# Output projection of the latent phase as three fp32r products of high and low parts, in place of one f32 product

**Profiler page.** One profiled execution on the slowest core, in us unless ns is written; L12 is line 12 of the kernel. 1 busy time (PEld: TensorE's weight loads), 2 busy tenths in 40 slices (PEclk: granted clock), 3 DMA queues, 4 the chain that ended last, 5 costly groups with the idle time before them and its releaser, 6 DMA issues.

```text
span 2779.9 us, 97808 instructions
## 1 busy us (share of the span) xinstructions
PE 2633.9 (95%) x45088; PEld 1642.9 (59%) x45088; DVE 1592.3 (57%) x2930; ACT 912.8 (33%) x1805; POOL 126.6 (5%) x177
## 2 busy tenths in 40 slices
PE   3999999999989999989999999999999999899998
PEld 1556566656645555556666666666666666466565
DVE  5566666666655554556666656665666666444443
ACT  2333333333333333322333233322222222244443
POOL 0000000000001111100000000000000000000000
PEclk9999999999999999999999999999999999999999
DMA  3021011110133333210100000001000100121211
GB/s 116 33 68 42 26 46 45 42 42 27 42 91 105 121 99 124 72 39 17 43 17 21 17 28 17 32 17 32 17 32 17 32 17 17 43 73 62 73 43 54
DMA packets 68535, 131.97 MB, mean 47 GB/s; under 512 B 6944, under 2 KB 10528, under 8 KB 67872
## 3 DMA queue, kind: packets, MB, share of 16 engines
q1 hardware_dynamic: 68128, 125.73, 14.1%
HBM read 92.15 MB, written 33.55 MB: 45 GB/s over the span
## 4 chain that ended last, share of the span: by engine, by line
PE 92%; DVE 4%; issue 2%; ACT 1%; DMA 0%; SPq 0%; DVEq 0%; ACTq 0%; POOL 0%
PE ps L1448 16%; PE ps L493 13%; PE ps L1399 12%; PE ps L813 7%; PE ps L355 7%; PE ps L307 7%; PE ps L328 4%; PE ps L289 4%; PE ps L824 4%; PE ps L1413 4%; PE ps L841 3%; PE ps L862 3%; PE ps L339 3%; PE ps L369 2%; PE ps L1438 1%
## 5 line engine op out<-in xcount | busy, mean ns | idle before, releaser
L1448 PE MATMUL ps<-wvo,oT 128*128 128x512 f32 x1024 | 469.8, 599 | 0.9 <-DVE oT L1557 0.9
L1399 PEld LDWEIGHTS ps<-qaT,wq 128*128 128x128 f32 x2560 | 309.5, 189 | 67.2 <-issue 57.9
L1399 PE MATMUL ps<-qaT,wq 128*128 128x256 f32 x2560 | 337.4, 286 | 6.4 <-DVE qf L1548 4.5
L1448 PEld LDWEIGHTS ps<-wvo,oT 128*128 128x128 f32 x1024 | 184.6, 191 | 188.3 <-issue 187.0
L383 ACT ACTIVATE y<-ps,table 128x512 f32<-128x512 f32 x241 | 175.4, 778 | 291.4 <-PE ps L355 198.5
L383 ACT ACTIVATE x<-ps,table 128x512 f32<-128x512 f32 x242 | 172.3, 775 | 191.2 <-PE ps L289 99.3
L1548 DVE TENSOR_TENSOR qf<-ps,rope_turned 128x512 f32<-128x512 f32 x256 | 164.6, 685 | 83.6 <-PE ps L1399 83.6
L813 PE MATMUL ps<-wqkv_parts,yTs 128*128 128x512 f32 x768 | 201.3, 413 | 11.7 <-DVE ctxh L954 11.7
L307 PE MATMUL ps<-x,cw 32*64 32x512 f32 x3072 | 189.9, 610 | 18.6 <-issue 14.8
L355 PE MATMUL ps<-y,cw 64*32 64x512 f32 x3072 | 192.7, 614 | 7.3 <-issue 3.9
L1534 ACT ACTIVATE scores<-scores,rms 128x256 f32<-128x256 f32 x128 | 58.1, 500 | 399.6 <-DVE scores L1573 399.4
(11 more groups left out here) (187 smaller groups left out, 3517.3 us busy)
## 6 DMA issues: line engine op xcount, KB each, us to landing
x_after<-xres SPq DMA_DIRECT2D x96, 256.0 KB, 2.4
xin<-x_after SPq DMA_DIRECT2D x24, 1024.0 KB, 5.6
xres<-x_after SPq DMA_DIRECT2D x96, 256.0 KB, 2.6
xin<-x SPq DMA_DIRECT2D x8, 1024.0 KB, 5.8
xres<-x SPq DMA_DIRECT2D x32, 256.0 KB, 2.7
latent_stage<-w_o SPq DMA_DIRECT2D x8, 1024.0 KB, 5.3
out<-xres SPq DMA_DIRECT2D x32, 256.0 KB, 2.0
wqkv<-w_qkv SPq DMA_DIRECT2D x3, 1024.0 KB, 10.9
```

What stands on the lines that cost most here:

```text
L1399: mm = nc.tensor.matmul(k.pb[:, 2 + kind, j * T2:(j + 1) * T2], lhsT, rhs, start=m == 0, stop=m == len(factors) - 1)
L1448: mm = nc.tensor.matmul(k.pb[:, g, :], l.oT[:, g, hp, :], l.wvo[:, 4 * c + hp, :], start=c == 0 and hp == 0, stop=c == 3 and hp == 3)
```

**Starting point.**

| | before |
|---|---|
| median of 3 runs | 2780.7 us (2777.64 to 2783.62) |
| profiled execution, its own time | 2781.99 us |
| its span in the profile | 2779.9 us |
| TensorE matmul busy | 2633.9 us (95%) |
| VectorE busy | 1592.3 us (57%) |
| ScalarE busy | 912.8 us (33%) |
| share of TensorE in the chain that ended last | 92% |
| line of the O products in that chain | 16% |
| mean granted TensorE clock | 0.985 |
| traffic of the DMA queues | 131.97 MB |

**Computes.**

```python
x = x + attention(cond(x))            # block 1
x = x + experts(cond2(x))             # block 2
x = x + latent_attention(cond(x))     # block 3, the one that is changed
x = x + signed_ffn(cond2(x))          # block 4

def latent_attention(h, Wq_a, q_a_ln_w, Wq_b, Wkv_a, kv_a_ln_w, Wkv_b, Wo):
    H, Q_RANK, KV_RANK, NOPE, ROPE, VD = 32, 192, 64, 128, 64, 128
    q = rmsnorm(h @ Wq_a, q_a_ln_w) @ Wq_b            # per head: 128 plain + 64 rotated
    ckv = h @ Wkv_a                                   # 64 compressed + 64 rotated
    kv = rmsnorm(ckv[..., :KV_RANK], kv_a_ln_w) @ Wkv_b
    ...
    probs = softmax(causal(qf @ kf.T * 192 ** -0.5))
    o = probs @ v                                     # 32 heads of 128
    return o.reshape(b, s, H * VD) @ Wo               # 512 features
```

**Patch.** The O products become three fp32r products each: high part of `oT` with high part of the weights, low with high, and high with low, 24 a chunk, all into the same PSUM bank. The copies from PSUM to `oT` now round to fp32r (the high part), and VectorE subtracts that from PSUM for the low part, four subtractions a chunk. The low parts of the weights are made in the experts phase, one head pair at a time, and stored to device memory (`wvo_low`); in the latent phase 1 MB of them is loaded for each chunk into one buffer `wvl`, once the chunk before has ended. To make room, `square`, `t1`, `t2` and the raw signs share memory with other tiles; the raw signs are loaded later, and the sign weights are made in three pieces: two (`WS.0`, `WS.2`) ahead of the last softmax, one (`WT.1`) after the last O.

```diff
@@ orders
-    LATENT: ("V3", "O3"),
+    LATENT: ("V3", "O3", "WT"),
-EVEN_LATENT = (("C2", "NF.0", "NF.1") + parts("Q0", 0, 3) + ("V3", "Q0.3") + parts("O3", 0, 5) + ("S0",)
-               + parts("O3", 5, 8) + ("C4",) + parts("Q1", 0, 3) + ("V0", "Q1.3") + parts("O0", 0, 5)
-               + ("S1",) + parts("O0", 5, 8))
+EVEN_LATENT = (("C2", "NF.0", "NF.1") + parts("Q0", 0, 3) + ("V3", "Q0.3") + parts("O3", 0, 15) + ("S0",)
+               + parts("O3", 15, 24) + ("C4",) + parts("Q1", 0, 3) + ("V0", "Q1.3") + parts("O0", 0, 15)
+               + ("S1",) + parts("O0", 15, 24))
...
-EVEN_LATENT_DVE = ("C2", "NF.0", "NF.1", "Q0.0", "V3", "Q0.1", "X0.0", "O3", "X0.1",
+EVEN_LATENT_DVE = ("C2", "NF.0", "NF.1", "Q0.0", "V3", "Q0.1", "X0.0", "O3", "WT.1", "X0.1",
                    "C4", "Q1.0", "V0", "Q1.1", "X1.0", "X1.1")
-NEXT_LATENT_DVE = ("Q3.0", "V2", "Q3.1", "NN.0", "X3.0", "NN.1", "X3.1")
+NEXT_LATENT_DVE = ("Q3.0", "V2", "Q3.1", "WS.0", "WS.2", "NN.0", "X3.0", "NN.1", "X3.1")
@@ latent_loads (experts phase)
+    if 11 <= i - 1 <= 26:
+        sp.wait_ge(k.lat_low, i - 1)
+        sp.dma_start(l.low[i - 12], l.wvs[:, :].bitcast(F32)).then_inc(k.wvl_stored, 16)
@@ new
+def latent_low(sp, k, l, i):
+    if i == 0:
+        sp.wait_ge(k.wvl_stored, 16 * HP)
+        sp.wait_ge(k.out_ready, 2 * GROUPS)
+    sp.wait_ge(k.o_done, i)
+    c = i % 4
+    sp.dma_start(l.wvl[:, :, :].bitcast(F32), l.low[4 * c:4 * c + 4].rearrange("h p n -> p h n")
+                 ).then_inc(k.wvl_loaded, 16)
@@ latent_weights_vector (experts phase)
+    if 10 <= i < 26:
+        dve.wait_ge(k.lat_high, i + 1)
+        dve.wait_ge(k.wvl_stored, 16 * (i - 10))
+        nc.vector.tensor_tensor(l.wvs[:, :], k.pb[:, 2, :], l.wvo[:, i - 10, :].bitcast(F32),
+                                ALU.subtract).then_inc(k.lat_low, 1)
@@ latent_tensor
         if part == 0:
-            pe.wait_ge(k.oT_ready, 4 * i + 4)
+            pe.wait_ge(k.oT_high, 4 * i + 4)
             if c == 0:
                 pe.wait_ge(k.out_ready, 2 * GROUPS + 2 * pair)
-        g, hp = divmod(part, 4)
-        mm = nc.tensor.matmul(k.pb[:, g, :], l.oT[:, g, hp, :], l.wvo[:, 4 * c + hp, :],
-                              start=c == 0 and hp == 0, stop=c == 3 and hp == 3)
-        if part == 7:
+        if part == 8:
+            pe.wait_ge(k.oT_ready, 4 * i + 4)
+        if part == 16:
+            pe.wait_ge(k.wvl_loaded, 16 * i + 16)
+        kind, g, hp = part // 8, part // 4 % 2, part % 4
+        mm = nc.tensor.matmul(k.pb[:, g, :], l.oT[:, int(kind == 1), g, hp, :],
+                              l.wvl[:, hp, :] if kind == 2 else l.wvo[:, 4 * c + hp, :],
+                              start=c == 0 and kind == 0 and hp == 0,
+                              stop=c == 3 and kind == 2 and hp == 3)
+        if part == 23:
             mm.then_inc(k.o_done, 1)
@@ latent_vector, slot V
         for b in range(2, GB):
-            v.tensor_copy(l.oT[:, :, :, b * S:(b + 1) * S]..., k.pc[:, b, 0:T2]...).then_inc(k.oT_ready, 1)
+            v.tensor_copy(product(l, 0, b), k.pc[:, b, 0:T2]...).then_inc(k.oT_high, 1)
+        dve.wait_ge(k.oT_high, 4 * i + 4)
+        for b in range(GB):
+            v.tensor_tensor(product(l, 1, b), k.pc[:, b, 0:T2]...,
+                            product(l, 0, b).bitcast(F32), ALU.subtract).then_inc(k.oT_ready, 1)
@@ sync_program
+        if t // GROUPS == LATENT and t % 2 == 0:
+            latent_low(sp, k, k.latent, 2 * (t - 2 * GROUPS))
         if t >= 2:
             store(sp, k, t - 2)
         if t < ALL_GROUPS:
             load_residual(sp, k, t)
+        if t // GROUPS == LATENT:
+            if t % 2 == 1:
+                latent_low(sp, k, k.latent, 2 * (t - 2 * GROUPS))
+            latent_low(sp, k, k.latent, 2 * (t - 2 * GROUPS) + 1)
-        if t == 2 * GROUPS + 4:
+        if t == 3 * GROUPS - 2:
             signs_loads(sp, k, k.signs, d)
```

More of the change, by code:

```diff
@@ L117, in parts @@
     return tuple(f"{name}.{j}" for j in range(lo, hi))
-EVEN_LATENT = (("C2", "NF.0", "NF.1") + parts("Q0", 0, 3) + ("V3", "Q0.3") + parts("O3", 0, 5) + ("S0",)
-               + parts("O3", 5, 8) + ("C4",) + parts("Q1", 0, 3) + ("V0", "Q1.3") + parts("O0", 0, 5)
-               + ("S1",) + parts("O0", 5, 8))
[L123 to L126, removed]
+EVEN_LATENT = (("C2", "NF.0", "NF.1") + parts("Q0", 0, 3) + ("V3", "Q0.3") + parts("O3", 0, 15) + ("S0",)
+               + parts("O3", 15, 24) + ("C4",) + parts("Q1", 0, 3) + ("V0", "Q1.3") + parts("O0", 0, 15)
+               + ("S1",) + parts("O0", 15, 24))
+ODD_LATENT = (("C3",) + parts("Q2", 0, 3) + ("V1", "Q2.3") + parts("O1", 0, 9) + ("CT",)
+              + parts("O1", 9, 15) + ("S2",) + parts("O1", 15, 24))
+NEXT_LATENT = (parts("Q3", 0, 3) + ("V2", "Q3.3", "NN.0") + parts("O2", 0, 15) + ("S3", "NN.1")
+               + parts("O2", 15, 24))
 EVEN_EXPERTS = ("C2", "B2", "B1", "B3", "C4", "WL", "BB")
@@ L183 @@
     LATENT: (EVEN_LATENT_DVE, ODD_LATENT_DVE + NEXT_LATENT_DVE,
-             EVEN_LATENT_DVE, ODD_LATENT_DVE + ("C1",) + NEXT_LATENT_DVE + ("WS",)),
+             EVEN_LATENT_DVE, ODD_LATENT_DVE + ("C1",) + NEXT_LATENT_DVE),
     SIGNS: (SWAP_SIGNS_DVE, ODD_SIGNS_DVE, EVEN_SIGNS_DVE, LAST_SIGNS_DVE),
@@ L522, in allocate @@
     k.pc, k.pb = k.ps[:, 0:4, :], k.ps[:, 4:8, :]
-    k.arena_bytes = 140544
+    k.arena_bytes = 142112
     k.base = nc.sbuf_base
@@ L1155, in latent_tiles @@
     l.wq2 = sb("wq2", [P, HP, 2, 2 * CR], F32R)
-    l.wvo = sb("wvo", [P, HP, D])
+    l.wvo = sb("wvo", [P, HP, D], F32R)
     l.wa = sb("wa_parts", [P, 2, KC, QK], F32R)
@@ L1159, in latent_tiles @@
     l.stage = sb("latent_stage", [P, 2, STAGE])
+    l.wvs = sb("wvo_low_stage", [P, D], F32R)
     l.qln = k.sb("qln", [P, 2])
@@ L1171, in latent_tiles @@
     l.q2 = sb("q2", [P, 2, 2, R2])
-    l.square = sb("square", [P, 2, QR + CR])
     l.ms = sb("ms", [P, 2, 2])
     l.rms = sb("rms", [P, 2, 2, 2])
-    l.t1 = sb("t1", [P, 2, RO])
-    l.t2 = sb("t2", [P, 2, RO])
     l.kc = sb("kc", [P, 2, 2, 2, CR])
@@ L1182, in latent_tiles @@
     l.qf = sb("qf", [P, 3, 4, T2])
+    l.square = Region(nc, k, k.base, sb.at)("square", [P, 2, QR + CR])
     l.sc = sb("scores", [P, 2, 2, 4, S])
+    again = Region(nc, k, k.base, sb.at)
+    l.t1 = again("t1", [P, 2, RO])
+    l.t2 = again("t2", [P, 2, RO])
     l.prT = sb("probsT", [P, 2, 2, 4, S])
@@ L1186, in latent_tiles @@
     l.den = sb("mden", [P, 16])
-    l.oT = sb("oT", [P, 2, 4, P])
+    l.oT = sb("oT", [P, 2, 2, 4, P], F32R)
+    l.wvl = sb("wvo_low", [P, 4, D], F32R)
     k.latent_end = sb.at
@@ L1261, in latent_weights_tensor @@
         pe.wait_ge(k.lat_loaded[6 + m // 2], 32)
-        pe.wait_ge(k.lat_low, 10)
+        pe.wait_ge(k.lat_low, i)
         pe.wait_ge(k.lat_high, i)
@@ L1460, in latent_next_tensor @@
         if pair == 0:
-            pe.wait_ge(k.lat_low, 11)
+            pe.wait_ge(k.lat_low, CHUNKS)
             pe.wait_ge(k.lat_high, CHUNKS)
@@ L1486, in latent_next_tensor, with product @@
         mm.then_inc(k.k_turned, 1)
+def product(l, part, b):
+    return l.oT[:, part, :, :, b * S:(b + 1) * S].rearrange("p g h s -> p (g h) s")
 def latent_scalar(act, nc, k, l, slot, n, part):
@@ L1526, in latent_scalar @@
         for b in range(2):
-            nc.scalar.copy(l.oT[:, :, :, b * S:(b + 1) * S].rearrange("p g h s -> p (g h) s"),
-                           k.pc[:, b, 0:T2].rearrange("p (n s) -> p n s", s=S)
-                           ).then_inc(k.oT_ready, 1)
+            nc.scalar.copy(product(l, 0, b), k.pc[:, b, 0:T2].rearrange("p (n s) -> p n s", s=S)
+                           ).then_inc(k.oT_high, 1)
     if slot[0] == "X":
@@ L1556, in latent_vector @@
         for b in range(2, GB):
-            v.tensor_copy(l.oT[:, :, :, b * S:(b + 1) * S].rearrange("p g h s -> p (g h) s"),
-                          k.pc[:, b, 0:T2].rearrange("p (n s) -> p n s", s=S)
-                          ).then_inc(k.oT_ready, 1)
+            v.tensor_copy(product(l, 0, b), k.pc[:, b, 0:T2].rearrange("p (n s) -> p n s", s=S)
+                          ).then_inc(k.oT_high, 1)
+        dve.wait_ge(k.oT_high, 4 * i + 4)
+        for b in range(GB):
+            v.tensor_tensor(product(l, 1, b), k.pc[:, b, 0:T2].rearrange("p (n s) -> p n s", s=S),
+                            product(l, 0, b).bitcast(F32), ALU.subtract).then_inc(k.oT_ready, 1)
     sc = l.sc[:, :, :, :, :].rearrange("p r g h s -> p (r g h) s")
@@ L1652, in signs_tiles @@
     s.hT = sb("hT", [P, 2, KC, P], F32R)
+    s.raw = Region(nc, k, k.base, WORK - 10240, WORK)("raw", [P, 3, KC, D // 4], mybir.dt.int32)
     sb = Region(nc, k, k.base, k.latent_end)
-    s.raw = sb("raw", [P, 3, KC, D // 4], mybir.dt.int32)
     s.fac = sb("fac", [P, KC])
@@ L1661, in signs_loads @@
 def signs_loads(sp, k, s, d):
+    sp.wait_ge(k.b1_done, 3 * GROUPS)
     sp.dma_start(s.raw[:, :, :, :], d["k_signs"].rearrange("j (c p) n -> p j c n", p=P)
@@ L1674, in signs_factors, with signs_weights @@
```

(32 more changed lines are left out.)

**Effect.** New time over old: 0.9782, so faster.

The changed kernel takes 2722.6 us (median of 4 runs, 2720.12 to 2724.8) against 2782.2 us before (now also the median of 4 runs): a ratio of 0.9782, 95% interval 0.9766 to 0.9797, so about 60 us off. The profiled execution took 2724.42 us, its span is 2722.2 us. TensorE busy fell from 2633.9 to 2551.0 us, VectorE busy rose from 1592.3 to 1686.7 us, and the queues moved 203.36 MB in place of 131.97.

What follows compares the result with a forecast made beforehand. It took TensorE to bound the latent phase, with work nearly without a gap. Terms: -88 products, +10 softmax waiting, -6 phase end, +4 experts phase, sum -80 us; predicted 2700 us, between 2674 and 2732.

Steps and rivals of the forecast that it cites:

- The main cause: Latent phase, output projection on TensorE: 24 fp32r products replace f32 ones, removing 1.4 us a chunk, 88 us in all (63 at worst).
- the loads are hidden: Latent phase: each chunk's 1 MB load of low weight parts lands in about 5.3 us, within some 12 us available.
- the softmax takes some back in the odd groups: Odd groups, between scores and probabilities-values product: TensorE's work shrinks by 0.6 us, becoming waiting, about 10 us over 16 pairs.
- the step that said that the subtractions and the later key and query work should hide: VectorE, each chunk: four subtractions, 1.6 us, end about 2.4 us after the values; low parts are wanted near 3.1 us.
- The wait at the end of the phase: End of latent phase: a 7.72 us wait behind the sign weights mostly goes, some 6 us, as they are made earlier.
- The 4 us for making the low parts in the experts phase: Experts phase, where the low weight parts are made: small losses, 4 us added.

**Why the prediction was right, and where 20 us of it went.**

**The main cause holds: the fp32r products take 81 us of work off TensorE, and 60 us of that reach the time.** The forecast said that a chunk's O products shrink from 6.9 to 5.5 us, 1.4 us in 64 chunks, 88 us. Summed over all chunks they shrank from 454.9 to 373.9 us, 81.0 us, which is all that TensorE's busy time lost between the first and the last O product (1145.83 to 1064.82 us). The forecast is 7 us too large: it priced every chunk by products in unbroken runs, while a chunk is cut into two or three pieces, and the mean chunk took 7.11 us before and 5.84 after. With the products alone put back to f32, and all the rest of the change kept, the kernel took 2792 us, a little more than the 2782 to 2787 us before the change: the rest of the change together brings no gain. The Trainium skill, page "FP8 and Floating Point Precision", section "TensorE Precision Notes", says that true FP32 takes four passes through the array and that there is a reduced FP32 which truncates. No run here shows the passes, nor that fp32r is that reduced form. The measured ratio is not far from four: in the longer of a chunk's pieces an f32 product of 512 columns takes 0.88 us from start to start (five in 4.38 us), an fp32r product 0.235 (fifteen in 3.53 us), 3.7 times.

**Right: the loads are hidden.** The forecast set 5.3 us a load against some 12 us of slack. A load landed in 5.7 us, and with one load in place of 64 the stretch from first to last O product took 1097.5 us against 1097.4.

**Right in kind, three times too large: the softmax takes some back in the odd groups.** The forecast said that less O work between the scores S2 of a pair's chunk 2 and its product V2 of probabilities and values would become waiting, 0.6 us in each of 16 pairs, 10 us. From the O product after S2 to V2 both kernels take 6.55 us (1847.86 to 1854.41 before, 1822.14 to 1828.69 after), so there the softmax sets the time, and the wait at V2 grew from 0.18 to 0.57 us. But this holds in 8 pairs only: in every second pair a convolution stands between S2 and V2, and no wait is left. In the whole stretch these waits grew from 1.4 to 4.5 us, 3.1 us in place of 10. With S2 six products earlier they vanished.

**Wrong: the step that said that the subtractions and the later key and query work should hide.** It weighed the low parts only against the O products that multiply them, and these indeed never wait for them. It left out who else waits for VectorE once a pair:

- The next pair's first product (NN.0) overwrites two of the PSUM banks that the subtractions read, and it comes ahead of the O products. It waits 12.3 us in all (15 times) for the subtractions. In the pair shown, from V2 to this product the kernel before takes 2.47 us, the kernel after 3.29. Letting it wait for the subtractions of its own two banks alone cut the wait to 2.5 us. The Trainium skill, page "PSUM — Partial Sum Buffer", section "PSUM bank collisions raise a hardware error", has the rule "Semaphore-guard PSUM by bank × quadrant (by bank is the simple version), not by address." The rule is there against collisions; what a wait costs that counts more banks than are touched is measured here. This wait counts all four banks where two are meant; its line is that of the kernel before, but it counted copies then and counts the later subtractions now. Here the narrower wait is worth 7.6 us between the first and the last O product.
- The convolution C2 waits another 7.5 us for the low part of the next pair's turned queries, which VectorE makes behind half a softmax. Before, the longer O work covered this, and with the f32 products put back the wait was gone. Making the low part first took the wait away and put one of 6 us at the next query product.

Together 20 us that the forecast did not have.

**Smaller terms.** The wait at the end of the phase fell from 7.72 to 3.45 us, 4.3 where 6 were forecast; no run takes apart what ended it. The 4 us for making the low parts in the experts phase did not come: from the last scores product of the first phase to the first O product both kernels take 442 us (797.4 to 1239.5 before, 802.2 to 1244.1 after).

**The account, and some luck.** Of the stretch from the start of the first O product to that of the last (1159.8 us before, 1097.4 us after): -81.0 products, +3.1 softmax, +12.3 next pair's first product, +7.5 convolution, -4.3 phase end, together -62.4, as measured. The first phase, whose code is the same, took 4.8 us longer in the profile after, so the span fell by 57.7 us (2779.9 to 2722.2) where 80 were forecast. That the miss is about as long as the two new waits is luck: the products came 7 us short and the softmax took 7 us less than forecast, and these two errors cancel; so nearly do the smaller terms and the longer first phase.

**What to carry to other kernels.**

When a saturated engine gets cheaper work, every helper chain that ran beside the old work has that much less cover: check each consumer of the helper engine, and not only the consumer of what the change adds. Count also in how many places a wait or a price read at one place holds: here a price read off unbroken runs of products and a wait read in one pair were each taken for all. A subtraction that reads a PSUM bank is also a hold on that bank, so look for the next writer of it, and let that writer wait for its own banks only. A wait that vanishes when one piece is moved ahead is explained, but it is only won if the helper engine has room for what it pushed back.

**What the runs showed of the hardware.**

An f32 product of 512 columns stands in the trace as two records 0.43 us apart; an fp32r one as a single record, 0.235 us from start to start in a run of 15 (3.53 us), with a fresh 128x128 weight load each time (granted clock 1.00). The 63 loads of 1 MB more raised the DMA share of the stretch from 0.08 to 0.25 and changed no engine's busy time by more than 0.3 us. Unchanged code in the first phase ended up to 11 us apart in eight profiles (794.4 to 805.8 us); part of TensorE's idle time there is booked as "issue", and what makes the spread was not looked into.
